# First attention of a two-layer block: two heads in lockstep on the two row halves of TensorE, with the PSUM banks divided anew

## The diff under test

Two chosen heads of a sequence are now one unit: head 0 on rows 0 to 63 and head 1 on rows 64 to 127 of the operands. There are 8 such units and 32 blocks; a block has 16 key tiles with two heads each. A score is made of four terms of 64 rows or less (high times high, high times low, low times high, and a row of ones times the negated maxima), each issued for head 0 and then for head 1, so eight matmuls for a pair of tiles where there were four. The maximum chunks come in pairs, one for each head. The exponentials of both heads lie beside each other, and the two column halves of the weighted sums now belong to the two heads. The banks are four for scores (two pairs), three that chunks, transposed maxima, row sums and block turns use in rotation, and one for weighted sums. The weighted sums run in four batches of four tile pairs, the last of them at tile 1 of the next block; the join of the row sums moves to tile 5 and the end of the block to tile 9 of the next block. VectorE now adds every fourth tile, GpSimd the others. The block end transposes the sums against the identity instead of folding them, so the constant `fold` and its making go away.

The diff of the first attention follows, as its added lines; what they replace stands in the kernel above.

```diff
+def attend0(nc, qk_hi, qk_lo, v0, gates, o0, ident, passed):
+    W = 2
+    HALF = P // W
+    units = B * K0 // W
...
+    RING, BANKS, SLOTS = 8, 4, 3
+    hi_v, lo_v = (a.rearrange("r (u w) d n -> u r (w d) n", w=W) for a in (qk_hi, qk_lo))
+    v0_v = v0.rearrange("b p t (k e) -> b k p t e", k=K0 // W)
+    o0_v = o0.rearrange("(b q s p) (k e) -> b k q p s e", b=B, p=P, s=S, k=K0 // W)
+    by_vector = [x for x in range(KT) if x % 4 == 3]
+    by_pool = [x for x in range(KT) if x % 4 != 3]
+    NV, NP = W * (len(by_vector) - 1), W * (len(by_pool) - 1)
+    VALUES_AT = {1: (-1, 12, 16), 5: (0, 0, 4), 9: (0, 4, 8), 13: (0, 8, 12)}
+    PEAK_AT, FINISH_AT, TOTAL_AT = 1, 9, 5
+    def present(t):
+        far, mid, prev = (0 <= t + d < n_blocks for d in (2, 1, -1))
+        items = []
+        for x in range(KT):
+            if far:
+                items += [("chunk", x, w) for w in range(W)]
+            if mid and x == PEAK_AT:
+                items.append(("peak", x, 0))
+            if prev and x == FINISH_AT:
+                items += [("sums", x, 0), ("turn", x, 0), ("turn", x, 1)]
+        return items
+    ALL = present(1)
+    def first_item(t):
+        if isinstance(t, int):
+            return sum(len(present(b)) for b in range(-2, t))
+        return sum(len(present(b)) for b in range(-2, 1)) + (t - 1) * len(ALL)
+    def body_of(at):
+        d = [d for d in (0, -1, 1, 2) if at(d) is not None][0]
+        return at(d).t - d
+    def items_at(at, x):
+        t = body_of(at)
+        items = present(t) if isinstance(t, int) else ALL
+        for n, (kind, y, part) in enumerate(items):
+            if y == x:
+                number = first_item(t) + n
+                slot = (number if isinstance(t, int) else first_item(1) + n) % SLOTS
+                yield kind, part, number, slot
+    def finish_number(t):
+        items = present(t + 1) if isinstance(t, int) else ALL
+        return first_item(t + 1) + items.index(("turn", FINISH_AT, 1))
+    assert len(ALL) % SLOTS == 0
...
+        q_hi, q_lo, k_hi, k_lo = (sb(n, [P, 2, T], F32R) for n in ("q_hi", "q_lo", "k_hi", "k_lo"))
+        v = sb("v", [P, 2, KT, W * DH0])
+        gate, scale = sb("gate", [P, units * W]), sb("scale", [P, units * W])
+        gate_u, scale_u = sb("gate_u", [P, 2, W]), sb("scale_u", [P, 2, W])
+        ones, unit_row = sb("ones", [P, 1]), sb("unit_row", [P, P], F32R)
+        probs = sb("probs", [P, RING, W, BLOCK])
+        sum_v, sum_p = sb("sum_v", [P, 2, W, BLOCK]), sb("sum_p", [P, 2, W, BLOCK])
+        sums = sb("sums", [P, W, BLOCK])
+        part = sb("part", [P, W, S, QB])
+        peak, row = sb("peak", [P, W * S]), sb("row", [W * S, 2, P], F32R)
+        minus = sb("minus", [P, 2, BLOCK], F32R)
...
+        inv, factor = sb("inv", [P, S, W]), sb("factor", [P, S, W])
+        out = sb("out", [P, 2, S, W, DH0])
+        score_ps, item_ps = pb("score_ps", [P, BANKS, BLOCK]), pb("item_ps", [P, SLOTS, BLOCK])
+        pv_ps = pb("pv_ps", [P, BLOCK])
...
+        item_ready, item_read = sem("item_ready"), sem("item_read")
+        peaked, row_in = sem("peaked"), sem("row_in", 2)
...
+        u_ready, factored, out_stored = sem("u_ready"), sem("factored"), sem("out_stored", 2)
+        LOADS = 5
...
         @block.sync
...
             def load(s):
...
+                i = s.side
...
+                for dst, src in ((q_hi, h[0]), (k_hi, h[1]), (q_lo, l[0]), (k_lo, l[1])):
+                    e.dma_start(dst[:, i].bitcast(F32), src).then_inc(unit_in[i], 16)
+                e.dma_start(v[:, i], at_step(at_step(v0_v, s.b // (K0 // W)), s.b % (K0 // W))).then_inc(unit_in[i], 16)
             def body(at):
...
                 if first is not None and first.q == 0:
...
                 if mid is not None:
...
+                    for kind, _, number, _ in items_at(at, PEAK_AT):
+                        if kind == "peak":
+                            e.wait_ge(item_read, number + 1)
+                    for w in range(W):
+                        e.dma_start(minus[w * HALF:w * HALF + 1, mid.slot].bitcast(F32).rearrange("o (s p) -> o s p", s=S),
+                                    row[w * S:(w + 1) * S, mid.slot].bitcast(F32)).then_inc(row_in[mid.slot], 16)
                 if prev is not None:
...
+                    e.wait_ge(item_read, finish_number(prev.t) + 1)
...
+                    e.dma_start(at_step(at_step(o0_v, prev.b // (K0 // W)), prev.b % (K0 // W))[prev.q],
+                                out[:, prev.slot].rearrange("p s w d -> p s (w d)")).then_inc(out_stored[prev.slot], 16)
...
+            e.wait_ge(consts, 4)
...
             for slot in range(2):
...
+        N = W * KT
+        def bank_before(x):
+            return x - BANKS if x >= BANKS else max(y for y in range(N) if y % BANKS == x) - N
         @block.tensor
         def _(e):
...
+            e.wait_ge(consts, 4)
+            def score(s, x):
+                for n, (k_, q_) in enumerate(((k_hi, q_hi), (k_hi, q_lo), (k_lo, q_hi), (unit_row, minus))):
+                    for w in range(W):
+                        y = x * W + w
+                        rows = slice(w * HALF, (w + 1) * HALF)
+                        if n == 0 and w == 0:
+                            wait(e, exp_done, s.t * N + max(bank_before(x * W + i) for i in range(W)) + 1)
+                        if n == 3 and w == 0 and x == 0:
+                            e.wait_ge(row_in[s.slot], (s.turn + 1) * 16 * W)
+                        lhs = k_[rows] if k_ is unit_row else k_[rows, s.side, x * P:(x + 1) * P]
+                        rhs = q_[rows, s.slot] if q_ is minus else q_[rows, s.side, s.q * BLOCK:(s.q + 1) * BLOCK]
+                        mm = e.matmul(score_ps[:, y % BANKS], lhs, rhs, start=(n == 0), stop=(n == 3))
+                        if n == 3:
+                            mm.then_inc(scores_ready, 1)
+            def chunk(s, x, w, number, slot):
...
+                if x == 0 and w == 0:
...
+                wait(e, item_read, number - (SLOTS - 1) + (1 - w))
+                rows = slice(w * HALF, (w + 1) * HALF)
+                e.matmul(item_ps[:, slot], q_hi[rows, s.side, s.q * BLOCK + j * P:s.q * BLOCK + (j + 1) * P],
+                         k_hi[rows, s.side, kc * BLOCK:(kc + 1) * BLOCK], start=True, stop=True).then_inc(item_ready, 1)
+            def turn_peak(s, number, slot):
+                e.wait_ge(peaked, s.t + 1)
+                wait(e, item_read, number - SLOTS + 1)
+                e.transpose(item_ps[0:W * S, slot, 0:P], peak[:], ident).then_inc(item_ready, 1)
             def pv(s, x):
                 if x == 0:
...
+                e.wait_ge(exp_done, s.t * N + (x + 1) * W)
+                for w in range(W):
+                    mm = e.matmul(pv_ps[w * DH0:(w + 1) * DH0, :], v[:, s.side, x, w * DH0:(w + 1) * DH0],
+                                  probs[:, x % RING, w], start=(x == 0), stop=(x == KT - 1))
+                mm.then_inc(pv_done, 1)
+            def total_sums(s, number, slot):
+                e.wait_ge(summed, (s.t + 1) * W)
+                wait(e, item_read, number - SLOTS + 1)
+                for w in range(W):
+                    for j in range(S):
+                        mm = e.matmul(item_ps[:, slot, w * S + j:w * S + j + 1], sums[:, w, j * P:(j + 1) * P], ones[:],
+                                      start=True, stop=True)
+                mm.then_inc(item_ready, 1)
+            def turn(s, half, number, slot):
+                if half == 0:
...
+                wait(e, item_read, number - SLOTS + 1)
+                for i in range(S // 2):
+                    j = half * S // 2 + i
+                    mm = e.transpose(item_ps[:, slot, i * P:(i + 1) * P], u[:, j * P:(j + 1) * P], ident)
+                mm.then_inc(item_ready, 1)
             def body(at):
...
                 for x in range(KT):
                     if cur is not None:
...
+                        score(cur, x)
+                    items = list(items_at(at, x))
+                    for kind, w, number, slot in items:
+                        if kind == "chunk":
+                            chunk(far, x, w, number, slot)
+                    if x in VALUES_AT:
+                        d, lo, hi = VALUES_AT[x]
+                        if at(d) is not None:
+                            for y in range(lo, hi):
+                                pv(at(d), y)
+                    for kind, half, number, slot in items:
+                        if kind == "peak":
+                            turn_peak(mid, number, slot)
+                        if kind == "sums":
+                            total_sums(prev, number, slot)
+                        if kind == "turn":
+                            turn(prev, half, number, slot)
...
         @block.scalar
         def _(e):
             def body(at):
...
+                cur, prev = at(0), at(-1)
+                if cur is not None and cur.q == 0:
+                    e.wait_ge(staged, (cur.b + 1) * 2)
```

(140 more changed lines are left out.)

118 lines of the change are left out of this document (9 added, 109 removed).

## The program it belongs to

```python
def _L0_ffn_ref(x, Wq, bq, Wk, bk, Wv, bv, Wr, br, Wo, bo):
    ...
    g = jnp.take_along_axis(gates_all, top_idx, axis=1)[:, :, None, None]
    ...
    Qk = jnp.take_along_axis(Q, idx, axis=1) * g
    Kk = jnp.take_along_axis(Kt, idx, axis=1) * g
    Vk = jnp.take_along_axis(V, idx, axis=1) * g
    scores = jnp.einsum('bksd,bktd->bkst', Qk, Kk) / jnp.sqrt(jnp.float32(dh))
    attn = jax.nn.softmax(scores, axis=-1)
    out = jnp.einsum('bkst,bktd->bksd', attn, Vk)
    out = out.transpose(0, 2, 1, 3).reshape(B, S, K * dh)
    return out @ Wo + bo
```

## The kernel as it stood

| | before |
|---|---|
| median of 3 runs | 4255.07 us (4252.24 to 4255.81) |
| profiled execution, its own time | 4256.29 us |
| profiled execution, span | 4254.6 us |
| granted TensorE clock, mean | 0.923 |
| TensorE matmul busy | 3907.2 us (92%) |
| VectorE busy | 3012.0 us (71%) |
| ScalarE busy | 2345.1 us (55%) |
| GpSimd busy | 1316.8 us (31%) |

### One profiled run, no edit

One profiled execution on the slowest core, in us unless ns is written; L12 is line 12 of the kernel. 1 busy time (PEld: TensorE's weight loads), 2 busy tenths in 40 slices (PEclk: granted clock), 3 DMA queues, 4 the chain that ended last, 5 costly groups with the idle time before them and its releaser, 6 DMA issues. The chain is left out here.

```text
span 4254.6 us, 79481 instructions
## 1 busy us (share of the span) xinstructions
PE 3907.2 (92%) x22864; PEld 2213.8 (52%) x22864; DVE 3012.0 (71%) x4235; ACT 2345.1 (55%) x4299; POOL 1316.8 (31%) x1781
## 2 busy tenths in 40 slices
PE   7577999999999999979995799999999999999997
PEld 3265555555555555558784344444444444444436
DVE  7745887777777777746664777777877787778731
ACT  6632455555555555524342366666766676767661
POOL 1100556566566656633331011111111111111110
PEclk9888999999999999989997699989998898989878
DMA  4357221113111221036555323333322222223207
GB/s 137 109 208 252 56 59 42 43 42 77 41 42 42 53 66 42 7 122 203 195 195 126 56 45 46 46 46 47 46 39 42 40 45 37 45 38 49 43 6 241
DMA packets 289846, 331.65 MB, mean 78 GB/s; under 512 B 133626, under 2 KB 227962, under 8 KB 275066
## 3 DMA queue, kind: packets, MB, share of 16 engines
q1 hardware_dynamic: 289402, 326.21, 31.2%
HBM read 182.89 MB, written 134.22 MB: 75 GB/s over the span
## 5 line engine op out<-in xcount | busy, mean ns | idle before, releaser
L1561 DVE TENSOR_REDUCE attend_part<-attend_item_ps 128x2 f32<-128x1024 f32 (+3 forms) x1280 | 1301.8, 1060 | 394.1 <-PE attend_item_ps L1433 255.4
L1510 ACT ACTIVATE attend_probs<-attend_score_ps 128x512 f32<-128x512 f32 (+3 forms) x2560 | 1178.4, 540 | 661.2 <-PE attend_score_ps L1461 658.4
L784 ACT ACTIVATE attend_probs<-attend_score_ps,attend_scale_u 128x512 f32<-128x512 f32 x1024 | 700.8, 688 | 538.7 <-PE attend_score_ps L742 498.3
L825 DVE TENSOR_REDUCE attend_part<-attend_chunk_ps 128x1 f32<-128x512 f32 x1024 | 674.0, 682 | 296.1 <-PE attend_chunk_ps L709 295.9
L807 POOL TENSOR_TENSOR attend_sum_p<-attend_sum_p,attend_probs 128x512 f32<-128x512 f32 x576 | 761.8, 1323 | 312.7 <-ACT attend_probs L784 273.0
L1461 PE MATMUL attend_score_ps<-attend_qs,attend_ks 49*128 49x512 f32 (+3 forms) x2560 | 792.8, 471 | 48.5 <-issue 23.0
L1541 POOL TENSOR_SCALAR_AFFINE_SELECT attend_probs<-attend_probs 128x128 f32<-128x128 f32 x1024 | 292.9, 294 | 1578.8 <-ACT attend_probs L1510 1559.5
L1433 PE MATMUL attend_item_ps<-attend_ks,attend_qs 48*128 48x512 f32 (+3 forms) x2560 | 622.6, 435 | 91.4 <-DMA attend_v<-v 54.4
L1461 PEld LDWEIGHTS attend_score_ps<-attend_qs,attend_ks 49*128 49x128 f32 x2560 | 349.5, 202 | 651.4 <-ACT attend_probs L1510 493.7
L1474 PE MATMUL attend_pv_ps<-attend_probs,attend_v 128*32 128x512 f32 (+3 forms) x5120 | 663.2, 593 | 0.0
L717 PE MATMUL attend_pv_ps<-attend_probs,attend_v 128*64 128x512 f32 x2048 | 495.9, 605 | 0.0
(11 more groups left out here) (201 smaller groups left out, 4008.6 us busy)
## 6 DMA issues: line engine op xcount, KB each, us to landing
attend_qs<-parts SPq DMA_DIRECT2D x96, 256.0 KB, 8.4
attend_ks<-parts SPq DMA_DIRECT2D x96, 256.0 KB, 19.1
qk_hi<-project_hi SPq DMA_DIRECT2D x32, 512.0 KB, 4.2
qk_lo<-project_lo SPq DMA_DIRECT2D x32, 512.0 KB, 5.3
o<-attend_out SPq DMA_DIRECT2D x128, 128.0 KB, 2.0
parts<-between_hi SPq DMA_DIRECT2D x32, 512.0 KB, 3.1
parts<-between_lo SPq DMA_DIRECT2D x32, 512.0 KB, 4.3
v<-between_vs SPq DMA_DIRECT2D x64, 256.0 KB, 3.0
```

Source lines behind the costliest of these rows:

```text
L784: e.activation(probs[:, x % RING], score_ps[:, x % BANKS], ACT.Exp, scale=scale_u[:, s.side:s.side + 1]).then_inc(exp_done, 1)
L825: e.tensor_reduce(part[:, x // QB, x % QB:x % QB + 1], chunk_ps[:, x % CBANKS], AX.X, ALU.max).then_inc(chunk_read, 1)
L1510: e.activation(probs[:, x % RING, off:], score_ps[:, x % BANKS, off:], ACT.Exp, scale=DH1 ** -0.5).then_inc(exp_done, 1)
L1561: last = e.tensor_reduce(part[:, u_ * W:(u_ + 1) * W, j, kc], bank[:, :, 0:width], AX.X, ALU.max)
```

## Timing with the edit

The edit saved 2.6% of the run time.

The changed kernel takes 4146.96 us (median of 4 runs, 4125.67 to 4155.63), the kernel before in the same rounds 4253.65 us (4248.67 to 4255.81). The ratio is 0.9743, with a 95% interval from 0.9705 to 0.9782: 107 us less, faster. The profiled execution spans 4153.9 us at a mean granted clock of 0.916.

A forecast was written before the change was run, and what follows sets the result against it. TensorE was taken to bound the first attention (busy 1375.66 of 1385.3 us). The terms -120 + 38 + 22 = -60 us gave a forecast of 4195 us, with a range of 4110 to 4285 us.

The forecast's parts named there:

- The scores cost the same and the maxima half: First attention: four score slots for two heads as before; maxima from two slots to one, 512 times 0.235 us, 120 us less.
- 38 us of new waits: First attention, between batches of four weighted sums: TensorE stalls an estimated 0.3 us per batch, 128 batches, 38 us more.
- 22 us more before the first score: Ahead of the first score: 64 maxima instead of 32 at VectorE's pace, 32 x 0.682 = 22 us more.
- Weighted sums and block ends unchanged: First attention: weighted sums already alternate column halves and keep their cost; block ends taken as a wash.
- The way to the other side: First attention: stalls drop the clock from 0.99 to 0.91, stage 1325 to 1441 us, kernel about 4311 us; slower given 0.14.
- the terms given back: First attention: the 38 us of stalls between batches and the 22 us before the first score, set against 120 us saved.

## Looking back

### Why the prediction was right on the direction and low on the gain

The main cause: the matmuls that make the score pieces for the row maxima now run two at a time, one for each head, on the two row halves of TensorE. In the first attention, where TensorE was busy for 1375.66 of 1385.3 us, that took 120 us of matmul slots away (from 992 to 480 slots of 0.235 us). When it alone was undone, with both matmuls of a pair on the same rows, the kernel took 4199.45 us in place of 4146.96 us. Only 52 us came back, as the waits beside scores and maxima fell by 63 us at the same time. With VectorE's reads of the maxima shortened in both kernels, the same undoing cost 97 us (4090.12 to 4187.03 us). And in the old order, maximum matmuls of half the length alone took the kernel from 4252.24 us to 4143.9 us. The Trainium skill says in "TensorE: Matmul & The Clock Gate", section "Part 3: Packing small matmuls — row/col tiling", that matmuls with fewer than 128 rows or columns can be given tiles of the array and run concurrently. The trace agrees for these two halves of 64 rows, with pairs 0.23 to 0.24 us apart where single ones were before.

It is not the whole gain: with the pairing undone the kernel was still 53 us faster than the kernel before (4199.45 against 4252.24 us). The second cause is that two heads now share their batches of weighted sums and their block ends. By the traces that is worth about 90 us of TensorE's time: 28 us in the weighted sums, 20 us in the block ends, and, as an estimate, 42 us at the edges of both, where a matmul slot lasts about 0.31 to 0.34 us in place of 0.235 us. No run put back just the separate batches and block ends. Against the two causes stand about 68 us more of waits for other engines, mostly VectorE, and 30 us more ahead of the first score.

Point by point:

- **The scores cost the same and the maxima half.** Right. The time of the scores went from 538.5 to 540.5 us, and the slots of the maxima from 233 to 113 us.
- **38 us of new waits, as ScalarE and VectorE lag between the batches of weighted sums.** Waits were to come and came, but this term was too small. All time beyond the slots beside scores and maxima grew by only 27 us, from 87 to 114 us, which looks near; but about 66 of the 87 us and 24 of the 114 us are the edges of batches and block ends, of which there are half as many or fewer now, so the waits for other engines grew by about 68 us. The pace was misread as well: two exponentials were taken at 2 x 0.688 = 1.38 us and two maxima at 2 x 0.682 = 1.36 us, against 1.18 us of TensorE. Back to back they overlap, and a pair took 1.17 and 1.22 us, so in a run of tiles neither engine lags much. The waits point to VectorE, which has its additions and block ends to do between the reads, and to the three banks that it empties. Weight loads for the maxima waited 90.8 us for it, where they had waited 26.0 us before; those of the scores waited 20.4 us for ScalarE, where they had waited 5.0 us. Halving the columns that VectorE reads took 57 us off the kernel; the wait for ScalarE then rose to 70.6 us, so it stands close behind.
- **22 us more before the first score.** It was 30 us (20.2 to 50.1 us). The prediction priced 32 more reads at VectorE's 0.682 us each. Back to back they would have taken 0.60 us each, as in the kernel before, 19 us in all. But TensorE and VectorE took turns, since a pair of maxima waits for the first read of the pair before, and a pair took 1.58 us instead of 1.21 us: 32 times, 12 us.
- **Weighted sums and block ends unchanged.** This is the step that failed, and it made the forecast of -60 us too small. The weighted sums fell from 483.9 to 455.7 us and the block ends from 100.1 to 79.8 us, 48 us in all, and the edges beside them by an estimated 42 us. There are four batches of weighted sums for two heads now, where each head had four, 128 fewer; doubling the number of batches in the changed kernel added 20.8 us to the weighted sums, 0.16 us for each batch, so most of the 28 us is entries of batches. The other 7 us fit the longest of the old batches, of six tiles at the end of a block: its median was 2.73 us and its mean 2.86 us, 8 us in 63 of them. For block ends, a fold of 64 columns for each head became one transpose of both heads, with the same number of row-sum matmuls, in one place of a block where there were four; this 20 us is read from the timeline and was not run alone.
- **The way to the other side, a fall of the granted clock from 0.99 to 0.91.** It did not come: the stage ran at 0.98, with TensorE busy for 1229.55 of 1242.9 us. The waits were many and short, 0.6 us in a run of four score pairs.

In sum, the forecast was -120 + 38 + 22 = -60 us. The traces give -120 + 68 + 30 - 90 = -112 us, and the timed runs -107 us. The time of 4147 us lay within the range of 4110 to 4285 us, below the 4195 us that was called likeliest. It lies that near in part by luck: the terms given back were 38 us too small in all, and a saving of 90 us was put at nothing, and the two misses offset each other in part.

### What to carry to other kernels

Where TensorE bounds a stage and a matmul uses 64 rows or fewer, two independent ones on the two row halves take one slot; look at once at which engine empties the banks, since waits for it take back a part of the gain (here about 68 us, against 120 us of slots). Take that engine's pace from start to start in a row of its instructions, not from the length of one: 0.61 us for a read that lasts 0.685 us. When two units are merged, also count everything that is now paid once for two: a batch cost 0.16 us to enter here and, by estimate, 0.19 us at its two edges, and batches and block ends together saved about 90 us of TensorE's time. And a part undone can give back less than it brought, since waits fill the room, so the experiment needs a version in which the filler is out of the way (52 against 97 us).

### What the runs showed that was not expected

Shorter batches of weighted sums were thought to smooth the flow. They made the kernel 90 us slower: 20.8 us in the batches themselves, and 68 us beside scores and maxima, where the time beyond the slots rose from 114 to 182 us. About 24 of the 68 us are the edges of 128 more batches. The rest lies where VectorE falls behind. In the changed kernel a long batch on TensorE (3.58 us) covers VectorE's two additions (2.9 us); batches of half that length, 1.87 us, do not cover them. The scores two tiles behind the additions, at tiles 3, 7 and 15 of a block, then stood 59 us above their slots in place of 8 us. That more than three banks in front of VectorE would have bridged this is likely, but no run shows it.
